# A graph network on one core: columns of the edge-free groups stored and reloaded between layers

### What is the reference?

```python
def _gine_conv(x, e, src, dst, W, b):
    m = relu(x[src] + e)
    aggr = segment_sum(m, dst, num_segments=x.shape[0])
    return relu((x + aggr) @ W + b)

init = x; h, e = x, edge_attr_256
for i in range(4):
    h = _gine_conv(h, e, src, dst, W_conv[i], b_conv[i])
    e = relu(e @ W_edge[i] + b_edge[i])
    h = batch_norm(h, gamma[i], beta[i])
h = _gine_conv(h, e, src, dst, W_conv[3], b_conv[3]) + init
x = layernorm(x + h)
agg = segment_sum((x @ M)[src], dst)
x = layernorm(x + relu(x @ W + agg))
```

### What was edited?

In layers 0 to 3 the output of a plain group (`out_p`, in columns) is also stored to a new table `plain_t`, beside the store of its rows. Layers 1 to 4 load `plain_t` into the buffer that held the rows, and `high_p`, `low_p` and `scale_span` read that buffer; `turn_p` is left to layer 0 and the final layer. `turn_f` in layers 1 to 4 waits for the last use of `ps_a` by a fused group, and `activate_p` waits until the store of the last columns has landed. x of the plain groups is no longer kept in `x_slots`: GpSimd gathers it from x again in layer 4.

```diff
+        plain_t = nc.dram_tensor("plain_t", [UNITS, P, H * QCOLS], F32).ap()
...
+        def plain_cols(m):
+
+            return rows_p[:, m % 3, :, :].rearrange("p t f -> p (t f)").rearrange("p (h j) -> p h j", h=H)
...
             def load_p(m):
                 s, j = m // UNITS, m % UNITS
-                wait(sp, p_stored, 16 * (unit(s - 1, j) + 1))
-                wait(sp, p_turned, m - 2)
-                if m - 3 < UNITS:
-                    wait(sp, x_p_kept[m % 3], 16 * ((m - 3) // 3 + 1))
-                if s == FINAL and j >= 3:
+                if (m - 3) // UNITS in (0, FINAL):
+                    sp.wait_ge(p_turned, turned(m - 3))
+                else:
+                    sp.wait_ge(p_split, H * (m - 2))
+                if s < FINAL:
+                    sp.wait_ge(p_t_stored, 16 * (unit(s - 1, j) + 1))
+                    sp.dma_start(rows_p[:, m % 3, :, :].rearrange("p t f -> p (t f)"), plain_t[j, :, :]).then_inc(
+                        rows_p_loaded[m % 3], 16)
+                    return
...
+            def store_columns(m):
+                sp.wait_ge(p_active, H * (m + 1))
+                sp.dma_start(plain_t[m % UNITS, :, :], out_p[:, :, :].rearrange("p h j -> p (h j)")).then_inc(p_t_stored, 16)
...
-            def keep_x_p(j):
-                keep_x(rows_p, j % 3, j, x_p_got, x_p_kept, group_of(j))
...
-            def load_x_p(j):
-                if j >= 2:
-                    sp.wait_ge(p_out, unit(LAST, j - 2) + 1)
-                sp.dma_start(norm_rows(1, j), group_rows(x_slots, group_of(j))).then_inc(
-                    x_p_loaded[j % 2], 16)
...
                     if s < LAST and k < PLAIN - 1:
+                        store_columns(m)
                         store_p(m)
...
+            def collect_norm_x(j):
+
+                if j >= 2:
+                    pool.wait_ge(p_out, unit(LAST, j - 2) + 1)
+                for t in range(QUAD):
+                    a = group_of(j) * QUAD + t
+                    gather(x, node_at[:, a:a + 1], norm_rows(1, j)[:, t, :], x_p_loaded[j % 2])
...
                     if k + 3 < FUSED:
                         collect(fused(s, k + 3))
+                    if s == LAST and 0 < k < PLAIN:
+                        collect_norm_x(k + 1)
...
-                    pe.wait_ge(p_split, H * (unit(s, min(k, PLAIN - 1)) + 1))
+                    if s == 0:
+                        pe.wait_ge(p_split, H * (min(k, PLAIN - 1) + 1))
+                    else:
+                        pe.wait_ge(f_scaled, H * n)
                     turn_f(n)
...
-                    if k < PLAIN - 1:
+                    if s == 0 and k < PLAIN - 1:
                         pe.wait_ge(f_scaled, H * (n + 1))
                         turn_p(m + 1)
...
             def activate_p(m):
                 s = m // UNITS
                 wait(act, p_back, m)
+                wait(act, p_t_stored, 16 * min(m, UNITS * LAST))
...
             def high_p(m):
-                act.wait_ge(p_turned, m + 1)
+                if m < UNITS:
+                    act.wait_ge(p_turned, turned(m))
+                else:
+                    act.wait_ge(rows_p_loaded[m % 3], rows_of(m, UNITS))
+                of = ps_a if m < UNITS else plain_cols(m)
                 wait(act, p_product, H * m)
                 for h in range(H):
-                    nc.scalar.activation(zp_high[:, h, :], ps_a[:, h, :], ACT.Copy, scale=scale[:, h:h + 1]).then_inc(
+                    nc.scalar.activation(zp_high[:, h, :], of[:, h, :], ACT.Copy, scale=scale[:, h:h + 1]).then_inc(
                         p_high, 1)
```

More of the change, by code:

```diff
@@ L91, in gnn_kernel @@
         nodes = [nc.dram_tensor(f"nodes{i}", [NP, D], F32).ap() for i in range(2)]
-        x_slots = nc.dram_tensor("x_slots", [NP, D], F32).ap()
+        x_slots = nc.dram_tensor("x_slots", [FUSED * QCOLS, D], F32).ap()
+        plain_t = nc.dram_tensor("plain_t", [UNITS, P, H * QCOLS], F32).ap()
         edge_t = nc.dram_tensor("edge_t", [FUSED, P, H * QCOLS], F32).ap()
@@ L359, in gnn_kernel @@
         x_f_got, x_p_got = slots("x_f_got", 3), slots("x_p_got", 3)
-        x_f_kept, x_p_kept = slots("x_f_kept", 3), slots("x_p_kept", 3)
+        x_f_kept = slots("x_f_kept", 3)
         e_loaded, got_loaded = slots("e_loaded", 3), slots("got_loaded", 3)
@@ L372, in gnn_kernel @@
         f_stored, p_stored = sem("f_stored"), sem("p_stored")
+        p_t_stored = sem("p_t_stored")
         e_shifted, e_turned = sem("e_shifted"), sem("e_turned")
@@ L398, in rows_of, with turned @@
             return 16 * len(range(units + (n - units) % 3, n + 1, 3))
+        def plain_cols(m):
+            return rows_p[:, m % 3, :, :].rearrange("p t f -> p (t f)").rearrange("p (h j) -> p h j", h=H)
+        def turned(m):
+            return m + 1 if m < UNITS else m + 1 - UNITS * (FINAL - 1)
         def fused(s, k):
@@ L497, in load_p @@
                 s, j = m // UNITS, m % UNITS
-                wait(sp, p_stored, 16 * (unit(s - 1, j) + 1))
-                wait(sp, p_turned, m - 2)
-                if m - 3 < UNITS:
-                    wait(sp, x_p_kept[m % 3], 16 * ((m - 3) // 3 + 1))
-                if s == FINAL and j >= 3:
+                if (m - 3) // UNITS in (0, FINAL):
[7 more added lines that the diff above has]
+                    return
+                sp.wait_ge(p_stored, 16 * (unit(s - 1, j) + 1))
+                if j >= 3:
                     wait(sp, p_mid, UNITS * (s - LAST) + j - 2)
@@ L505, in load_p @@
                     rows_p_loaded[m % 3], 16)
-            def keep_x(slot_rows, slot, n, of, to, g):
-                sp.wait_ge(of[slot], 16 * QUAD * (n // 3 + 1))
-                sp.dma_start(group_rows(x_slots, g), slot_rows[:, slot, :, :]).then_inc(to[slot], 16)
+            def store_columns(m):
+                sp.wait_ge(p_active, H * (m + 1))
+                sp.dma_start(plain_t[m % UNITS, :, :], out_p[:, :, :].rearrange("p h j -> p (h j)")).then_inc(p_t_stored, 16)
             def keep_x_f(k):
-                keep_x(rows_f, k % 3, k, x_f_got, x_f_kept, k)
-            def keep_x_p(j):
-                keep_x(rows_p, j % 3, j, x_p_got, x_p_kept, group_of(j))
+                sp.wait_ge(x_f_got[k % 3], 16 * QUAD * (k // 3 + 1))
+                sp.dma_start(group_rows(x_slots, k), rows_f[:, k % 3, :, :]).then_inc(x_f_kept[k % 3], 16)
             def load_x_f(k):
@@ L544, in layer @@
                     for k in range(2):
-                        keep_x_p(k)
                         keep_x_f(k)
@@ L549, in layer @@
                     for k in range(2):
-                        load_x_p(k)
                         load_x_f(k)
@@ L557, in layer @@
                         keep_x_f(k + 2)
-                    if s == 0 and k + 2 <= PLAIN:
-                        keep_x_p(k + 2)
                     if s > 0 and k + 2 < FUSED:
@@ L583, in layer @@
                             load_x_f(k)
-                        if 0 < k < PLAIN:
-                            load_x_p(k + 1)
                 if s == LAST:
@@ L589, in layer @@
                 if next_s < FINAL:
+                    store_columns(unit(s, PLAIN - 1))
                     for k in range(3):
@@ L593, in layer @@
                 store_p(unit(s, PLAIN - 1))
+                if next_s < FINAL:
+                    store_columns(unit(s, PLAIN))
                 load_p(unit(next_s, 0))
@@ L694, in collect_x_p @@
                 wait(pool, p_turned, j - 2)
-                wait(pool, x_p_kept[j % 3], 16 * (j // 3))
                 for t in range(QUAD):
@@ L759, in _ @@
                     collect(fused(s, k))
+                if s == LAST:
+                    pool.wait_ge(row_of_stored, 16)
+                    for j in range(2):
+                        collect_norm_x(j)
                 for k in range(FUSED):
@@ L997, in layer @@
                     update_edges(n, p_free(m - 1))
+                if s == 0:
+                    turn_p(m)
                 if s > 0:
-                    wait(pe, p_out, m - 1)
-                turn_p(m)
-                if s > 0:
+                    pe.wait_ge(p_out, m - 1)
                     wait_f_rows(n - 1)
@@ L1270, in scale_span @@
             def scale_span(s):
-                act.wait_ge(p_turned, unit(s, PLAIN) + 1)
+                m = unit(s, PLAIN)
+                if s == 0:
+                    act.wait_ge(p_turned, turned(m))
+                else:
+                    act.wait_ge(rows_p_loaded[m % 3], rows_of(m, UNITS))
+                of = ps_a if s == 0 else plain_cols(m)
                 act.wait_ge(f_split, H * fused(s, FUSED))
                 for h in range(H):
-                    nc.scalar.activation(z_f[:, h, :], ps_a[:, h, :], ACT.Copy, scale=scale[:, h:h + 1]).then_inc(
+                    nc.scalar.activation(z_f[:, h, :], of[:, h, :], ACT.Copy, scale=scale[:, h:h + 1]).then_inc(
                         span_scaled, 1)
@@ L1402, in copy_p @@
             def copy_p(j):
```

(7 more changed lines are left out.)

### What does the profiler show before the change?

One profiled execution on the slowest core, in us unless ns is written; L12 is line 12 of the kernel. 1 busy time (PEld: TensorE's weight loads), 2 busy tenths in 40 slices (PEclk: granted clock), 3 DMA queues, 4 the chain that ended last, 5 costly groups with the idle time before them and its releaser, 6 DMA issues.

```text
span 4908.2 us, 81891 instructions
## 1 busy us (share of the span) xinstructions
PE 4436.2 (90%) x27711; PEld 3815.6 (78%) x27711; DVE 3793.9 (77%) x8168; ACT 3250.2 (66%) x5538; POOL 2249.4 (46%) x2232
## 2 busy tenths in 40 slices
PE   5489999998999998999998999997888886998887
PEld 2148888887888887888887888886777776888886
DVE  8887766667888887888886888887999994555554
ACT  5576676666777775777775777775777784454444
POOL 0237777775555542322222232322333322777776
PEclk9799999999999999999999999999999998999999
DMA  0128888876777766777775777775778874555553
GB/s 24 53 80 300 302 304 308 301 275 222 259 255 258 255 232 214 258 256 255 258 243 200 253 259 255 258 256 194 297 292 303 303 298 138 175 172 171 172 171 124
DMA packets 360067, 1129.16 MB, mean 230 GB/s; under 512 B 65713, under 2 KB 92050, under 8 KB 359394
## 3 DMA queue, kind: packets, MB, share of 16 engines
q1 hardware_dynamic: 257154, 862.14, 49.6%
q0 software_dynamic: 102496, 261.75, 16.4%
HBM read 655.05 MB, written 468.60 MB: 229 GB/s over the span
## 4 chain that ended last, share of the span: by engine, by line
PE 50%; POOL 20%; DVE 11%; issue 10%; ACT 6%; DMA 2%; SPq 0%; DVEq 0%; ACTq 0%; POOLq 0%
PE ps_c L408 9%; PE ps_c L410 9%; PE ps_c L409 9%; POOL out_nodes L743 7%; POOL got L683 6%; PE ps_b L895 6%; PE ps_a L865 6%; PE ps_d L872 6%; POOL rows_p L683 3%; POOL rows_f L683 3%; PE ps_b L872 3%; DMA ein<-in_edge 1%; DVE got L1847 1%; DVE zf_low L1868 1%; ACT res_f L1300 1%
## 5 line engine op out<-in xcount | busy, mean ns | idle before, releaser
L683 POOL DMA_INDIRECT got<-nodes,src_row x1000 | 1041.5, 1041 | 1986.8 <-PE ps_b L895 1424.4
L895 PE MATMUL ps_b<-same,got 128*128 128x128 f32 x4800 | 595.7, 278 | 35.8 <-DMA got<-nodes,src_row 16.5
L895 PEld LDWEIGHTS ps_b<-same,got 128*128 128x128 f32 x4800 | 566.9, 194 | 43.8 <-issue 29.2
L1255 ACT ACTIVATE out_f<-ps_c,bias 128x512 f32<-128x512 f32 x500 | 338.7, 688 | 224.1 <-PE ps_c L410 224.0
L1212 ACT CAST zf_high<-z_f 128x512 fp32r<-128x512 f32 x500 | 296.0, 622 | 241.5 <-DVE z_f L1853 240.9
L408 PE MATMUL ps_c<-zp_high,wc_high 128*128 128x512 f32 x980 | 412.0, 420 | 18.7 <-DVE zp_low L1908 14.9
L408 PE MATMUL ps_c<-zf_high,wc_high 128*128 128x512 f32 x1000 | 416.3, 416 | 6.8 <-DVE zf_low L1868 6.8
L1882 DVE BATCH_NORM_STATS2 stats<-out_f 128x6 f32<-128x504 f32 x400 | 272.8, 684 | 181.5 <-ACT out_f L1255 181.1
L1235 ACT ACTIVATE got<-got 128x1024 f32<-128x1024 f32 x250 | 266.2, 1065 | 202.0 <-DVE got L1847 202.0
L409 PE MATMUL ps_c<-zf_low,wc_high 128*128 128x512 f32 x1000 | 394.5, 395 | 0.0
L410 PE MATMUL ps_c<-zf_high,wc_low 128*128 128x512 f32 x1000 | 394.2, 394 | 0.0
(11 more groups left out here) (358 smaller groups left out, 11574.1 us busy)
## 6 DMA issues: line engine op xcount, KB each, us to landing
nodes<-res_f SPq DMA_DIRECT2D x250, 512.0 KB, 4.0
rows_f<-nodes SPq DMA_DIRECT2D x250, 512.0 KB, 5.5
nodes<-res_p SPq DMA_DIRECT2D x245, 512.0 KB, 2.7
rows_p<-nodes SPq DMA_DIRECT2D x245, 512.0 KB, 6.1
edge_t<-e_out SPq DMA_DIRECT2D x200, 512.0 KB, 3.3
ein<-edge_t SPq DMA_DIRECT2D x200, 512.0 KB
ein<-in_edge SPq DMA_DIRECT2D x50, 512.0 KB
x_slots<-rows_f SPq DMA_DIRECT2D x50, 512.0 KB, 3.2
```

The source lines that it names most:

```text
L683: nc.gpsimd.indirect_dma_start(out=to, out_offset=None, in_=table, in_offset=bass.IndirectOffsetOnAxis(ap=index, axis=0)).then_inc(done, 16)
L895: last = nc.tensor.matmul(ps_b[:, h, c * P:(c + 1) * P], got[:, n % 3, c, h * P:(h + 1) * P], same[:, c, :], start=True, stop=True)
L1255: nc.scalar.activation(out_f[:, ho, :], ps_c[:, ho, :], ACT.Relu, bias=bias[:, ho:ho + 1]).then_inc(f_active, 1)
```

### How fast was the old version?

| | before |
|---|---|
| time, median of 3 runs (lowest to highest) | 4908.73 us (4907.96 to 4911.71) |
| the profiled execution: time, span | 4909.95 us, 4908.2 us |
| PE busy | 4436.2 us (90%) |
| DVE busy | 3793.9 us (77%) |
| ACT busy | 3250.2 us (66%) |
| POOL busy | 2249.4 us (46%) |
| DMA moved | 1129.16 MB, mean 230 GB/s |
| chain that ended last, by engine | PE 50%; POOL 20%; DVE 11%; issue 10%; ACT 6%; DMA 2% |

### What did the forecast say?

The prediction took TensorE to bound layers 1 to 3 and VectorE layer 4. It summed 4909 - 91 - 6 - 3 = 4809 us, said 4812 us for some late transfers, and gave a range of 4772 to 4858 us.

### What happened to the run time?

Run time went down by 1.4%.

| | before | after |
|---|---|---|
| time, median (lowest to highest) | 4909.5 us (4907.96 to 4911.71) | 4837.93 us (4832.27 to 4842.17) |
| ratio, 95% interval | | 0.9855 [0.9843, 0.9867] |
| the profiled execution's span | 4908.2 us | 4840.4 us |
| PE busy | 4436.2 us | 4317.4 us |
| DVE busy | 3793.9 us | 3781.8 us |

The kernel became 1.45% faster, some 72 us by the medians. The two profiled executions differ by 67.8 us. They can be cut at instructions that both have: the reciprocal of each batch norm (the `rstd` of VectorE), and VectorE's first copy to `cross` in layer 4, which follows the first edge sums.

A forecast was written before the change was run, and what follows sets the result against it.

The forecast's parts named there:

- What bounds the layers: Layers 1 to 3: TensorE sets the pace, busy 399.82 of 400 us; layer 4: VectorE, busy 543.81 of 560 us.
- The part that does not come back: Layers 1 to 3: the turning of out_p waits for ScalarE, 0.25 us of 0.87 us lost, about 0.62 us gained.
- The number of steps: Layers 1 to 3: 49 steps in each layer gain, 147 x 0.62 = 91 us in all.
- The 6 us in layer 4: Layer 4: VectorE's step may shorten slightly as zp_low reads columns from SBUF, 6 us gained.
- room for the repeated gathers: Layer 4: GpSimd, busy 175.88 of 560 us, can take on the repeated gathers of x.
- The traffic as the way to end slower: Layers 1 to 3: the added store makes data late, steps of 15.0 us, 93 us added, 5000 us; chance of slower 0.05.
- Layer 0: forecast as no change: Layer 0: the keeping of x is traded for a store of the same size, no change in time.
- the 3 us counted for the ends of layers: Ends of layers: 3 us gained.
- 3 us added for late transfers: Whole kernel: some transfers come late, so 4812 us was said instead of the sum of 4809 us.

### Why was the prediction right, and where it missed?

The main cause of the measured outcome (4909.5 to 4837.93 us) is TensorE's time in layers 1 to 3. A step there works on one fused group, one block of edges and one plain group. TensorE was busy 399.82 of 400 us there, and turning rows_p into columns took 0.87 us of each step of 14.37 us. The change takes that out, and a step takes 13.83 us; the three layers take 75.4 us less. With eight transposes of a constant put back in its place, and the columns still stored and loaded, the step was 14.37 us again and the kernel took 4904.15 us.

**What bounds the layers: right for most steps.** The forecast said that TensorE sets layers 1 to 3 and VectorE layer 4. In layer 4 the median step was 13.91 us before and 13.93 us after, although the same turning went away, with VectorE busy 97% of the time in both. In five steps of the changed kernel VectorE did not set the length: they took 15.4 us at a mean granted clock of 0.78, against 1.00 in most others, and in the one read closely VectorE waited 1.11 us for TensorE's edge sums. Over 49 steps that left layer 4 as long as before (679.7 and 680.6 us).

**The part that does not come back: right in kind, too small in size.** The forecast was that TensorE, without the turning, reaches the turning of out_p before ScalarE has finished out_p, and loses 0.25 us of the 0.87 us. It loses 0.33 us: 0.54 us a step came back. TensorE stands for 0.27 us between the two turnings in the trace; of the 0.06 us left over, 0.03 us lie between the turning of out_p and the product behind it (0.82 us, where it was 0.79), and the rest was not traced. With the turning of the next fused group's rows moved into that gap, the step fell to 13.49 us, 0.88 us less than before, and the kernel took 4779.39 us. So the loss was this wait and not some further bound on another engine.

**The number of steps: too large.** The forecast took the gain 49 times in each layer, 91 us in all. That is the right number of turnings, but not each of them shortens a step. The last two steps of a layer, which have no full plain group, took 11.54 and 11.13 us before and after in layer 1, and the first step is not typical either. The 46 steps that do have one give 3 x 46 x 0.54 = 74.5 us, near the 75.4 us measured. In the traces the second step gained 1.9 us in each layer and the 45 behind it 0.52 us on average, 75.5 us in all, and what the starts and ends of the layers gave and took cancels. Of the 16 us that were expected too much, some 12 us come from the size (147 x 0.08 us) and 4 us from the count.

**The 6 us in layer 4: wrong, and a loss was missed.** The forecast was that VectorE's step there gets shorter, as it reads columns from SBUF. VectorE makes zp_low no faster from SBUF than from PSUM: in the changed kernel its median is 744 ns from the loaded columns and 743 ns from `ps_a`. The Trainium skill, "VectorE: DVE Perf Modes", section "Specifications", says that VectorE sits closer to SBUF and ScalarE closer to PSUM. For VectorE no run here shows a gain from it. For ScalarE the trace agrees: zp_high has a median of 688 ns from PSUM and 717 ns from SBUF.

Layer 4 lost 10.3 us at its start instead. The forecast asked whether GpSimd has room for the repeated gathers over the whole layer, and it has: it is busy 283.18 of 460 us, and in that stretch VectorE never waits for a gather. It did not ask in what order they stand at the start, where GpSimd first waits for the stores of layer 3, then issues twelve gathers of edge sources at about 1.25 us each, and only then the first x. VectorE stood for 10.65 us. With the first x gathered ahead of that wait, the stretch went from 33.1 to 23.3 us, where it had been 22.8 us before the change, and the kernel took 4826.65 us (4825.26 us without one execution of 9259.37 us).

**The traffic as the way to end slower: did not happen.** Transfers rose from 256 to 304 GB/s in layer 2 and no wait there ends on one. With the store of the columns added to the kernel before, and nothing else, the traffic rose from 256 to 293 GB/s, close to the 36 GB/s forecast for it, and the step stayed at 14.37 us.

**Layer 0: forecast as no change, 4.1 us less.** Gathers of x for plain groups no longer wait there for the copy to `x_slots`. That is argued from the diff; no run isolates it, but in the three other runs made from the changed kernel layer 0 took 1118.0 to 1122.9 us, below the 1126.7 us before.

The time came out as 4837.93 us against 4812 us. The profiled executions show where: 19 us too much expected in layers 1 to 3 (16 us in the steps and the 3 us counted for the ends of layers), 7 us in layer 4 and behind it, where 6 us were expected and 1.4 us were lost, and 10 us at the start of layer 4; against that, 4 us gained in layer 0 and 3 us added for late transfers that did not come. That makes 29 us; by the medians it is 26 us, as the profiled execution is the slowest of its four. The term that decided the outcome, TensorE's time in layers 1 to 3, was right in its mechanism; that of layer 4 was a guess that failed, small enough not to matter.

One more reading. A transpose of a 128x128 float32 block has a duration of 272 ns in the timeline, but eight of them hold TensorE for 0.87 us, 109 ns each, since they overlap. The Trainium skill, "TensorE: Matmul & The Clock Gate", "Part 4: PE-mode transpose", gives about 275 ns for one in a kernel's context. The trace agrees for the duration. Eight times that, 2.2 us (an estimate from that page), is not what removing eight gave: it was 0.88 us a step once the wait behind them was filled.

### What carries over to other kernels?

Price removed work by the distance between the starts of its neighbours on the bounding engine, then ask which result that engine will now reach too early; here 0.33 of 0.87 us went to the wait for ScalarE, and moving independent work into the gap gave it back. Count only the steps that have the full pattern. When a transfer changes its engine, look at what stands ahead of it in the new engine's order at the edges of a stage, not only at that engine's mean load.

### What was not expected of the hardware?

In layer 2 of the kernel after, the DMA engines moved 304 GB/s at 0.86 of their time, and still no engine's wait there ends on a transfer. In layer 4, which VectorE bounds, five steps took 15.4 us instead of 13.9 where TensorE's granted clock had a mean of 0.78; with the turning of the next fused group's rows moved ahead of that of out_p there were none, and the clock was 1.00 (against 0.95) over the 460 us read; why it falls is not shown. ScalarE's instruction for zp_high takes 4% longer from SBUF (717 ns) than from PSUM (688 ns), while for VectorE's zp_low the two are equal (744 and 743 ns).
